# A float32 readout in one product in place of three passes over split operands

## What was changed

The readout takes the transposed E and the context as plain float32, in one product of four matmuls for each tile. The high and low parts of both are no longer made; ScalarE copies the transposed E to SBUF as before, to float32. The one product stands where the first of the three passes stood.

```diff
-        c_hi = sb("c_hi", [P, 2, MT, D], F32R)
-        c_lo = sb("c_lo", [P, 2, MT, D], F32R)
-        ET_hi = sb("ET_hi", [P, EBUF, MT * P], F32R)
-        ET_lo = sb("ET_lo", [P, EBUF, MT * P], F32R)
+        ET = sb("ET", [P, EBUF, MT * P], F32)
...
-            def split_c_lo(b):
-                pool.wait_ge(c_hi_ok, b + 1)
-                pool.tensor_tensor(c_lo[:, b % 2, :, :], c_sb[:, b, :, :], c_hi[:, b % 2, :, :].bitcast(F32),
-                                   ALU.subtract).then_inc(c_lo_ok, 1)
...
-            def split_c_hi(b):
-                act.wait_ge(c_in[b], 16)
...
-                act.activation(c_hi[:, b % 2, :, :], c_sb[:, b, :, :], ACT.Copy).then_inc(c_hi_ok, 1)
...
-                act.activation(ET_hi[:, t % EBUF, :], psum[:, PROB_BANK[t], :], ACT.Copy).then_inc(ET_hi_ok, 1)
+                act.activation(ET[:, t % EBUF, :], psum[:, PROB_BANK[t], :], ACT.Copy).then_inc(ET_ok, 1)
...
-            def split_ET_lo(t):
-                dve.wait_ge(ET_hi_ok, t + 1)
-                dve.tensor_tensor(ET_lo[:, t % EBUF, :], psum[:, PROB_BANK[t], :], ET_hi[:, t % EBUF, :].bitcast(F32),
-                                  ALU.subtract).then_inc(ET_lo_ok, 1)
...
-            def readout_a(t):
-                pe.wait_ge(ET_hi_ok, t + 1)
-                pe.wait_ge(c_hi_ok, t // RT + 1)
+            def readout(t):
+                pe.wait_ge(ET_ok, t + 1)
                 for j in range(MT):
-                    pe.matmul(psum[:, READOUT_BANK[t], 0:D], ET_hi[:, t % EBUF, j * P:(j + 1) * P],
-                              c_hi[:, (t // RT) % 2, j, :], start=(j == 0), stop=False)
...
+                    last = pe.matmul(psum[:, READOUT_BANK[t], 0:D], ET[:, t % EBUF, j * P:(j + 1) * P],
+                                     c_sb[:, t // RT, j, :], start=(j == 0), stop=(j == MT - 1))
                 last.then_inc(readout_mm, 1)
...
-            readout_a(2)
+            readout(2)
             pe.wait_ge(max_ok, 4)
             transpose_E(3)
             pe.wait_ge(xsT_lo_ok, 4)
             scores_a(5)
             scores_b(5)
             scores_c(5)
-            readout_b(2)
-            readout_c(2)
             transpose_E(4)
-            pe.wait_ge(ET_lo_ok, 4)
+            pe.wait_ge(ET_ok, 4)
...
-            readout_a(6)
-            readout_b(6)
+            readout(6)
             pe.wait_ge(w1T_ok, 1)
             transpose_E(7)
             hidden(0)
-            readout_c(6)
             pe.wait_ge(w2T_ok, 1)
-            readout_a(7)
-            readout_b(7)
-            readout_c(7)
+            readout(7)
```

More of the change, by code:

```diff
@@ L184, in gated_block @@
         cT_lo_ok = sem("cT_lo_ok")
-        c_hi_ok = sem("c_hi_ok")
-        c_lo_ok = sem("c_lo_ok")
         scores_mm = sem("scores_mm")
@@ L190, in gated_block @@
         e_tr = sem("e_tr")
-        ET_hi_ok = sem("ET_hi_ok")
-        ET_lo_ok = sem("ET_lo_ok")
+        ET_ok = sem("ET_ok")
         readout_mm = sem("readout_mm")
@@ L379, in _ @@
             ln1_rstd(0)
-            split_c_lo(0)
             ln1_rstd(1)
@@ L383, in _ @@
             normalise(3)
-            split_c_lo(1)
             ln1_rstd(2)
@@ L398, in _ @@
             hidden_descale(0)
-            split_c_lo(2)
             quant1_scale(0)
@@ L402, in _ @@
             quant1(1)
-            split_c_lo(3)
             ln2_moments(1)
@@ L485, in exp, with copy_ET @@
                                accum_out=row_sum[:, t:t + 1]).then_inc(exp_ok, 1)
-            def split_ET_hi(t):
+            def copy_ET(t):
                 act.wait_ge(e_tr, t + 1)
@@ L537, in _ @@
             tanh_gates()
-            split_c_hi(0)
             split_cT_hi(0, 0)
@@ L541, in _ @@
             split_xsT_hi(0)
-            split_c_hi(1)
             split_cT_hi(1, 0)
@@ L550, in _ @@
             exp(1)
-            split_ET_hi(0)
+            copy_ET(0)
             mask_to_bias(3)
             split_cT_hi(2, 0)
-            split_ET_hi(1)
+            copy_ET(1)
             weight_abs(0)
@@ L562, in _ @@
             split_cT_hi(3, 1)
-            split_ET_hi(2)
+            copy_ET(2)
             exp(3)
-            split_c_hi(2)
-            split_ET_hi(3)
+            copy_ET(3)
             exp(4)
@@ L569, in _ @@
             quant_w1(1)
-            split_ET_hi(4)
+            copy_ET(4)
             exp(5)
-            split_c_hi(3)
-            split_ET_hi(5)
+            copy_ET(5)
             copy_q1T(0)
             exp(6)
-            split_ET_hi(6)
+            copy_ET(6)
             exp(7)
             copy_w2T(0)
-            split_ET_hi(7)
+            copy_ET(7)
             gelu(0)
@@ L745, in _ @@
             split_xsT_lo(1)
-            split_ET_lo(0)
             split_cT_lo(2, 0)
-            split_ET_lo(1)
             mask_and_max(2)
@@ L762, in _ @@
             mask_and_max(4)
-            split_ET_lo(2)
             invert_step1(0)
-            split_ET_lo(3)
             mask_and_max(5)
@@ L769, in _ @@
             split_cT_lo(3, 1)
-            split_ET_lo(4)
             add_readout(3)
@@ L774, in _ @@
             add_readout(4)
-            split_ET_lo(5)
             mask_and_max(6)
@@ L782, in _ @@
             copy_w1T(1)
-            split_ET_lo(6)
             invert_step1(1)
             row_absmax(2)
-            split_ET_lo(7)
             readout_scales(3)
@@ L994, in _ @@
             transpose_E(1)
-            readout_a(0)
+            readout(0)
             scores_b(2)
             scores_c(2)
-            pe.wait_ge(ET_lo_ok, 1)
+            pe.wait_ge(ET_ok, 1)
             transpose_xs(2)
-            readout_b(0)
-            readout_c(0)
             pe.wait_ge(max_ok, 3)
-            readout_a(1)
+            readout(1)
             sum_weight_abs(0)
-            readout_b(1)
-            readout_c(1)
             scores_b(3)
@@ L1029, in _ @@
             scores_c(5)
-            readout_b(2)
-            readout_c(2)
             transpose_E(4)
-            pe.wait_ge(ET_lo_ok, 4)
+            pe.wait_ge(ET_ok, 4)
             scores_a(6)
             pe.wait_ge(max_ok, 6)
-            readout_a(3)
-            readout_b(3)
-            readout_c(3)
+            readout(3)
             pe.wait_ge(x1_ok, 3)
-            readout_a(4)
-            readout_b(4)
-            readout_c(4)
+            readout(4)
             transpose_E(5)
@@ L1048, in _ @@
             scores_c(6)
-            readout_a(5)
-            readout_b(5)
-            readout_c(5)
+            readout(5)
             scores_a(7)
```

## The computation

```python
scores = jnp.einsum('bsd,bmd->bsm', hidden_states, memory_tokens) * scale
scores = jnp.where(memory_mask[:, None, :], scores, neg_inf)
attn = jax.nn.softmax(scores, axis=-1)
readout = jnp.einsum('bsm,bmd->bsd', attn, memory_tokens)
# feed-forward: both products on operands rounded to int8 / to -1, 0, 1
scale = 127.0 / jnp.clip(jnp.max(jnp.abs(x), axis=-1, keepdims=True), EPS, None)
return jnp.clip(jnp.round(x * scale), -128.0, 127.0) / scale
```

## The kernel as it stood

| | |
|---|---|
| time, median of 3 runs | 66.6 us (66.45 to 66.76) |
| the profiled execution's span | 64.7 us |
| busy: TensorE, its weight loads | 55.8 us, 43.2 us |
| busy: VectorE, ScalarE, GpSimd | 52.3 us, 50.4 us, 45.0 us |
| low part of the context (GpSimd, x4) | 9.6 us, 2396 ns each |
| low part of transposed E (VectorE, x8) | 5.4 us, 682 ns each |
| high part of transposed E (ScalarE, x8) | 4.8 us, 601 ns each |
| readout, three passes (TensorE, x32 each) | 5.3, 5.2, 5.3 us |
| TensorE idle until a context transfer, before the transposes | 1.5 us and 0.8 us |
| chain of waits, from 28.33 to 44.05 us | TensorE, but for 0.05 us |

### Profiler output for the unedited kernel

The page is one execution under the profiler, slowest core; times in us unless marked ns, Lnnn a source line. Parts: engine busy times, 40 slices in busy tenths (PEclk is TensorE's granted clock), DMA queues, the critical chain, the costliest instruction groups (busy, mean ns, idle before and its releaser), DMA issues.

```text
span 64.7 us, 1260 instructions
## 1 busy us (share of the span) xinstructions
PE 55.8 (86%) x382; PEld 43.2 (67%) x384; DVE 52.3 (81%) x141; ACT 50.4 (78%) x75; POOL 45.0 (70%) x89
## 2 busy tenths in 40 slices
PE   2982769889999999999999999999894699989930
PEld 1312568568699998889999898873432557769810
DVE  3033796899995999999998799979899999998440
ACT  0701899999999699789964368998999999999400
POOL 4005198898808699899269988795989999994000
PEclk9999999999999999999999999999999999999999
DMA  0389999999910000000000000000000001022442
GB/s 0 129 166 349 410 374 359 394 408 407 369 41 0 0 15 0 0 0 0 0 5 0 0 10 5 0 0 0 0 0 0 0 22 60 10 81 81 162 162 81
DMA packets 4198, 6.63 MB, mean 103 GB/s; under 512 B 608, under 2 KB 2656, under 8 KB 4192
## 3 DMA queue, kind: packets, MB, share of 16 engines
q1 hardware_dynamic: 3904, 6.55, 28.5%
q10 hardware_dynamic: 288, 0.00, 0.2%
HBM read 5.51 MB, written 1.05 MB: 101 GB/s over the span
## 4 chain that ended last, share of the span: by engine, by line
PE 43%; ACT 25%; DVE 11%; DMA 8%; issue 7%; SPq 1%; ACTq 0%
ACT h L524 9%; DMA c_sb<-in_ctx_dram 8%; PE psum L968 7%; PE psum L907 6%; PE psum L901 5%; PE psum L895 5%; PE psum L886 4%; ACT q2T L531 4%; ACT c_hi L469 3%; PE psum L865 3%; ACT cT_hi L461 3%; PE psum L950 3%; ACT mask_bias L474 2%; PE psum L872 2%; PE psum L879 2%
## 5 line engine op out<-in xcount | busy, mean ns | idle before, releaser
L311 POOL TENSOR_TENSOR c_lo<-c_sb,c_hi 128x1024 fp32r<-128x1024 f32 x4 | 9.6, 2396 | 3.3 <-ACT c_hi L469 3.3
L702 DVE TENSOR_REDUCE absmax<-h 128x1 f32<-128x1024 f32 x8 | 9.5, 1205 | 0.1
L524 ACT ACTIVATE h<-psum,descale 128x1024 f32<-128x1024 f32 x8 | 8.8, 1118 | 0.3 <-PE psum L950 0.3
L968 PE MATMUL psum<-w2T,q2T 128*128 128x256 bf16 x64 | 8.0, 272 | 0.8 <-ACT q2T L531 0.7
L950 PE MATMUL psum<-w1T,q1T 128*128 128x512 bf16 x30 | 7.8, 380 | 0.4 <-ACT h L524 0.2
L375 POOL TENSOR_SCALAR q<-h,qscale 128x1024 int8<-128x1024 f32 x7 | 7.8, 1124 | 0.2
L531 ACT ACTIVATE q2T<-psum 128x1024 bf16<-128x1024 int8 x8 | 7.8, 1049 | 0.0
L968 PEld LDWEIGHTS psum<-w2T,q2T 128*128 128x128 bf16 x64 | 6.0, 97 | 2.2 <-ACT q2T L531 1.3
L484 ACT ACTIVATE E<-E,neg_max 128x512 f32<-128x512 f32 x8 | 5.8, 725 | 1.5 <-DVE neg_max L623 1.5
L491 ACT ACTIVATE ET_hi<-psum 128x512 fp32r<-128x512 f32 x8 | 4.8, 601 | 2.5 <-PE psum L886 2.5
L635 DVE TENSOR_TENSOR cT_lo<-psum,cT_hi 128x512 fp32r<-128x512 f32 x8 | 5.4, 685 | 0.5 <-ACT cT_hi L461 0.5
(11 more groups left out here) (83 smaller groups left out, 144.6 us busy)
## 6 DMA issues: line engine op xcount, KB each, us to landing
w_sb<-in_L_ffn_w_dram SPq DMA_DIRECT2D x2, 1024.0 KB, 9.8
c_sb<-in_ctx_dram SPq DMA_DIRECT2D x3, 512.0 KB, 8.7
x_sb<-in_x_dram SPq DMA_DIRECT2D x4, 256.0 KB, 7.0
out_dram<-x1c SPq DMA_DIRECT2D x8, 128.0 KB, 1.7
c_sb<-in_ctx_dram SPq DMA_DIRECT2D x2, 256.0 KB, 4.9
mask_sb<-in_mask_BxS_bk_dram SPq DMA_DIRECT2D x1, 256.0 KB, 6.3
gates<-in_g_xattn_dram ACTq DMA_DIRECT2D x1, 0.5 KB, 3.7
gates<-in_g_ffn_dram ACTq DMA_DIRECT2D x1, 0.5 KB, 4.9
```

The costliest lines, as they stand in the source:

```text
L311: pool.tensor_tensor(c_lo[:, b % 2, :, :], c_sb[:, b, :, :], c_hi[:, b % 2, :, :].bitcast(F32), ALU.subtract).then_inc(c_lo_ok, 1)
L524: act.activation(h[:, t % HBUF, :], psum[:, n:n + 2, :].rearrange("p a n -> p (a n)"), ACT.Gelu, scale=descale1[:, t:t + 1]).then_inc(gelu ...
L702: dve.tensor_reduce(absmax2[:, t:t + 1], h[:, t % HBUF, :], AX.X, ALU.max, apply_absolute_value=True).then_inc(absmax2_ok, 1)
L968: last = pe.matmul(psum[:, FFN_BANK[t], 0:D], q2T[:, t % HBUF, j * P:(j + 1) * P], w2T[:, j, :], start=(j == 0), stop=(j == HT - 1))
```

## Forecast, written ahead of the run

TensorE's work, nearly always busy from about 13.6 to 44 us, was taken to bound the kernel, not the splits. 66.6 + 2.5 - 0.3 - 0.3, less about 0.4 for slack, gave 68.1 us, range 66.7 to 69.2 us.

## On the chip

Change in run time: +4.8%.

The change made the kernel slower: 69.70 us (69.46 to 69.84, 4 runs) against 66.53 us (66.20 to 66.76, 4 runs), a ratio of 1.0475 with a 95% interval of 1.043 to 1.0519. That is 3.2 us more. The span of the profiled execution went from 64.7 to 67.9 us.

A forecast was written before the change was run, and what follows sets the result against it.

The forecast's parts named there:

- The length of the product: TensorE's readouts: one float32 product takes about 1.72 us, 0.31 us more than three passes; eight take 2.5 us more.
- weight loads: Caveat on TensorE's float32 speed, read from transposes: these could be bound by their weight loads instead; no size given.
- Work removed from the other engines is worth little: Of 9.6 us removed on GpSimd, about 5.4 on VectorE and 4 on ScalarE, little is on the path.
- the start: Two early context casts, 1.06 and 0.95 us in the chain, count 0.3 us, since TensorE awaits the context's transfer.
- the wait on a low part at 28 us: The third tile's low split, 0.61 us, holds TensorE up by 0.3 us; later splits end under TensorE's work.
- slack: Ahead of GELU: about 0.4 us taken off the forecast time.
- tile 6's product ahead of the last transposes: Tile 6's readout moves whole, delaying the copy and table load before the first GELU; it brings nothing back.
- The strongest way to the other side: Early casts and split save their full 2.6 us, outweighing 2.5 us; 66.2 us with VectorE's relief. Faster overall: 0.09.

## Review

### Why the prediction was right or wrong

The kernel lost 3.2 us, 66.53 to 69.70 us. The main cause is that TensorE, busy for 30.3 of the 30.5 us from 13.6 to 44.1 us in the kernel before, was given a longer product: with the float32 product cut by its matmuls and set where the three passes had stood, the kernel took 68.18 us, 1.0276 times the time of before, so the product's length, less what the removed splits give back, is some 1.8 us of the loss. The other 1.3 us, up to the 1.0475 times of the change, are the places to which the product was moved. The forecast was 68.1 us, with a range to 69.2 us; it had the direction and was too low by the second part.

**The length of the product** was forecast at 1.72 us for each readout, 2.5 us for all eight more than three passes. It measured 1.73 us, against 1.41 us for three passes, 2.6 us for eight; the step held. The Trainium skill states ("FP8 and Floating Point Precision", TensorE Precision Notes) that true float32 takes four passes through the array. The trace comes near it: 0.43 us for a float32 matmul of 256 columns against 0.117 us for a float32r one, 3.7 times, in two instructions of nearly twice the time each. The forecast left open that weight loads might set the pace instead. The traces speak against it: the records of a weight load are the same length, 190 ns in the float32 product and 188 ns in the passes, whose matmuls follow each other every 117 ns; and the two float32 instructions of the one-column weight sum, each with a weight load of its own, take 0.12 us in the chain and the step behind them 0.1 us more than elsewhere, where two of 256 columns take 0.43 us.

**Work removed from the other engines is worth little** was right. With the low parts of both operands left out and three passes kept, the kernel took 66.34 against 66.48 us, a ratio of 0.9983 (0.9949 to 1.0017). With all splits made again beside the float32 product it took 70.23 against 69.70 us, 0.5 us more, with overlapping intervals. The forecast's 1.0 us for relief (0.3 for the start, 0.3 for the wait on a low part at 28 us, 0.4 for slack) was not far off in size when the order was kept: the products alone are 2.6 us longer, and the kernel lost 1.8 us, relief of 0.8 us (in the traces the last addition began 1.6 us later, relief of 1.0 us). Not all of that is owed to the splits: with every split kept and three more float32r matmuls for each tile, 2.8 us of work cost 2.2 us. And only a part lay where the forecast put it. The wait at 28 us went. The start came 0.26 us earlier in the run with the old places, but only 0.05 us in the change, where the context's transfer ended later. The slack ahead of GELU does not show in any trace: in the kernel after, the second hidden product begins 2.91 us later than before and the last addition 2.93 us later (what lies behind that addition makes it 3.2 us in the spans). Some of the relief was a wait that the forecast did not see: before, the transposes at 17.58 us took 0.70 us, since GpSimd, behind a split, ended the second tile's rows, for which all but the first of them had to wait, only at 17.67 us; in the run with the old places they took 0.44 us.

**The step that failed is the order.** The forecast looked at one move only, tile 6's product ahead of the last transposes, said that it brings nothing back, and gave the moved order no time in its sum. The moves of the products of tiles 0, 1 and 2 are not in it. Moving alone costs 0.8 us: three passes of the old length, put together where the float32 product stands, took 67.13 us against 66.34 us in their old places, and 0.7 us of it was lost ahead of tile 6. With the longer product it is 1.3 us. The largest piece is at tile 0. Before, TensorE finished tile 2's scores, transposed the next rows and ran two passes of tile 0, 1.6 us in all, while VectorE took the maximum of those scores (0.7 us). Afterwards the whole product of tile 0 runs ahead of the scores, only the 0.44 us of transposes are left to cover the maximum, and tile 1's readout has to wait for it, because it writes the PSUM bank that held tile 2's scores (bank 6, the third entry of the first line and the second of the other):

```
SCORE_BANK = (3, 6, 6, 4, 1, 2, 4, 7)
READOUT_BANK = (1, 6, 5, 2, 5, 3, 3, 7)
```

TensorE stood idle for 0.35 us, and the readout behind it took 1.99 us in place of 1.73 us: 0.6 us. That cause is shown by a run: with tile 0's last three matmuls alone back behind the transposes, the wait was gone and the kernel took 69.11 us, 0.6 us less than 69.70 us. The rest is in smaller pieces of the same kind, read from the trace: the four transposes of tile 4, at 30.04 us, take 0.66 us in place of 0.44 us, because tile 2's whole product delays the transposes of tile 3 and with them ScalarE's exponential of tile 4; and tile 7's readout takes 1.88 us in place of 1.73 us, because nothing is left to run while ScalarE copies its operand. Both extra times are gone in the run with the old places, but tiles 2 and 6 were not put back one by one, so the causes of these two are argued from the trace and not shown by a run of their own.

**The strongest way to the other side**, the early casts of the context and a split worth their full 2.6 us in the chain, did not come about. The transposes of tile 0's E began at 13.57 us against 13.62 us: two casts of together 2.0 us were in the chain, and without them the context's transfer holds the same stage: it ended at 8.85 us in the kernel after, and TensorE waited 0.9 us for it. The 66.2 us named for that case also held some 0.3 us on VectorE that no row sized, as 66.6 + 2.5 - 2.6 is 66.5 us. A step's length in the chain was no measure here of what taking it away brings.

What stays open: the intervals leave 0.6 us either way on the 1.3 us of the order, 0.2 us of which is in the traces a later start and not an effect of the order, and the share of the product's length that was absorbed is known only roughly.

### What to carry to other kernels

Where an engine's instructions run in a fixed order, a change of a product's length is also a change of order: look at what ran in the places that become empty, and which wait of the same engine it had been covering. Three passes are three pieces to fill gaps with; a product that replaces them can be cut by its matmuls and set in the same places, which was worth some 1.3 us here. On an engine that is nearly always busy longer work costs most of its length (2.2 of 2.8 us here), and work taken from the other engines hardly pays: 18 us of busy time on GpSimd, VectorE and ScalarE bought at best about half a microsecond.

### What the runs showed of the hardware

That a float32 matmul is two instructions at about half the rate had been expected; for 256 columns each takes 0.216 us, and a float32r matmul 0.117 us. Not expected was how much a short wait costs besides its idle time: behind 0.35 us of idle time the next readout took 1.99 us, 0.26 us more than one that follows other matmuls, and a float32r pass 0.74 us in place of 0.47 us. In a stream the records of the float32 product, 379 ns long, overlap and start 216 ns apart; the first behind the wait is 483 ns long and has none before it to overlap with. So a wait of 0.35 us was worth 0.6 us, which is also what moving it away brought back. The ends of these records are modelled, so how the 0.6 us divide between waiting and starting again is less sure than their sum.
